# The bias product behind the first group product, and a normalisation in halves around the transposes of the last exponentials

## The chip, the core and the metric

One Trainium2 (trn2) chip, one core. The metric is the device time of one execution in microseconds. The engines run their own queues of instructions and meet only at semaphores: TensorE (PE), VectorE (DVE), ScalarE (ACT), GpSimd (POOL) and SyncE (SP, which here issues DMAs).

## The reference

`x` is 32 x 16 x 16 x 96, float32. With `H = 3` heads of 32 channels and windows of 16 tokens:

```python
def _gn(v, G=32, eps=1e-05):                    # group norm of each image, 3 channels to a group
    g = v.reshape(B_, H_, W_, G, C_ // G)
    m = mean(g, axis=(1, 2, 4)); s = var(g, axis=(1, 2, 4))
    return ((g - m) / sqrt(s + eps)).reshape(v.shape)

xn   = _gn(x)
qkv  = xn @ Wqkv + bqkv
attn = einsum('bgihd,bgjhd->bghij', q * SCALE, k)          # in each window of 16 tokens
bias = rel_table[REL_IDX].reshape(16, 16, H).transpose(2, 0, 1)
attn = softmax(attn + bias, axis=-1)
out  = einsum('bghij,bgjhd->bgihd', attn, v).reshape(B, G, P, D) @ Wm + bm
return x + out
```

## The kernel before

The 8192 tokens are cut into 16 chunks of 512 tokens, two images each. All engines run a software pipeline over steps s = 0 to 19, written out by hand: in step s, chunk s is transposed and its statistics are taken (x to PSUM, `bn_stats`, then the products with `group_avg`), chunk s-1 is normalised and multiplied to q, k and v, chunk s-2 gets its scores and exponentials, chunk s-3 the product of the exponentials with v and its normalisation, chunk s-4 the output product and the store. Each engine has its own `step` function, and the order of the calls there is the order of its queue; an instruction that waits for a semaphore holds everything behind it on its engine.

The names that the change and the prediction touch:

- `bias()` (PE, L701) multiplies `rel_win`, a window of the relative table fetched by an SP DMA (L293), with the one-hot matrix `key_hot`: it writes the bias of one pair of windows into `ps_bias`, a strip of `ps_s`. `copy_bias` (DVE, L514) transposes it into the rows 96 to 127 of `k_bd`, `mask_bias` (POOL, L341) puts -1e30 where two windows would mix, with two selects (L345, L348), and `spread_bias` (DVE, L519, instruction L527) copies the 32x96 table to all 16 pairs of a chunk, once for each of the two buffers of `k_bd`. `scores` (PE, L770) of the first two chunks wait for that.
- In step 0 the rsqrt of chunk 0 is split: DVE forms mean and variance (`first_rstd`, L614), POOL takes the power (L387), DVE multiplies `shift` (L625), and ACT normalises (L455). From step 1 on POOL does all of it (L373 to L384); in step 1 two memsets follow on POOL, of `o_t` (L390) and of the second buffer of `v_bd` (L392).
- `channel_stats` (DVE) is `bn_stats` (L567) twice and three small instructions (L570, L571, L573); `group_means` (L612) reads the group product (PE, L837) and releases POOL.
- In step 1 PE issues: `q_product` (its first half, the bias product, its second half), `group_stats_product` of chunk 1, `v_product`, `k_second_head`; then step 2 begins with chunk 2's transposes (L732).
- The end: steps 17 to 19 have no chunk to load. `normalise` (DVE, L632) divides by the sums of the exponentials, `transpose_o` (L653) transposes for the output product (PE, L765 for chunk 14, L754 for chunk 15), `transpose_exp` (L644) transposes the exponentials for `exp_v` (PE, L822). Chunk 15, the last one, goes in two parts of two blocks each; chunk 14 in one.

Of the kernel before, what the change touches and what calls it, by code (L numbers as in the profile page):

```python
# [30 lines left out]
ALU = mybir.AluOpType  # L31
# [12 lines left out]
def build_preact_window_attention(nc, x, w_qkv, b_qkv, w_m, b_m, rel_table, out):  # L44
    BATCH, HH, WW, C = x.shape
    GROUP_CH = C // 32
    N_REL, H = rel_table.shape
    D = C // H
# [8 lines left out]
    NB = TOK // P  # L57
    PPB = P // PAIR
    PAIRS = TOK // PAIR
    CHUNKS = BATCH * IMG // TOK  # L60
# [7 lines left out]
    with ExitStack() as ctx:  # L68
        def sb(name, shape):
            return ctx.enter_context(nc.sbuf_tensor(name, shape, F32))  # L70
# [4 lines left out]
        def sem(name):  # L75
            return ctx.enter_context(nc.semaphore(name))
# [33 lines left out]
        o_rcp = sb("o_rcp", [C, NB, PPB])  # L110
        o_n = sb("o_n", [C, NB, PPB, D])
# [11 lines left out]
        ps_o = ps_ok[0:C, :, 0:PPB * (D + 1)].rearrange("c b (j e) -> c b j e", e=D + 1)  # L123
# [61 lines left out]
        o_rcp_ready = sem("o_rcp_ready")  # L185
        o_normed = sem("o_normed")
# [313 lines left out]
        def _(dve):  # L500
# [13 lines left out]
            def copy_bias():  # L514

                dve.wait_ge(bias_done, 1)
                nc.vector.transpose(k_bd[C:P, 1, 0, :, :].rearrange("q h k -> q (h k)"), ps_bias).then_inc(bias_copied, 1)

            def spread_bias(par):  # L519

                table = k_bd[C:P, :, :, :, :].rearrange("q s n h k -> q s n (h k)")
                if par == 0:
                    dve.wait_ge(bias_masked, 2)
                else:
                    dve.wait_ge(bias_ready, 1)
                first = table[:, 1 - par, 0:1, :]
                nc.vector.tensor_copy(table[:, par, :, :], first.broadcast_to([PAIR, PAIRS, H * PAIR])).then_inc(bias_ready, 1)  # L527
# [78 lines left out]
            def group_means(st):  # L606
                if st.has(0):

                    dve.wait_ge(group_done, st.n(0))
                    if st.after(-1):  # L610
                        dve.wait_ge(norm_ready, st.n(-1))
                    nc.vector.tensor_reduce(group_stats[:, :, :], g_ps, AX_X, ALU.add).then_inc(group_copied, 1)  # L612

            def first_rstd():  # L614

                neg_mean = group_stats[:, 0, :]
                dve.wait_ge(group_copied, 1)
                nc.vector.tensor_tensor(mean_sq[:, :], neg_mean, neg_mean, ALU.mult).then_inc(first_rstd_steps, 1)
                dve.wait_ge(first_rstd_steps, 1)
                nc.vector.tensor_tensor(var[:, :], group_stats[:, 1, :], mean_sq[:, :], ALU.subtract).then_inc(first_rstd_steps, 1)  # L620
                dve.wait_ge(first_rstd_steps, 2)
                nc.vector.tensor_scalar(var_eps[:, :], var[:, :], 0.0, EPS, ALU.max, ALU.add).then_inc(first_rstd_steps, 1)

                dve.wait_ge(first_rstd_steps, 4)
                nc.vector.tensor_tensor(shift[:, 0, :], neg_mean, rstd[:, 0, :], ALU.mult).then_inc(norm_ready, 1)  # L625

            def normalise(st):
                if st.has(-3):

                    for part, b0, b1 in st.parts(-3):  # L630
                        dve.wait_ge(o_rcp_ready, st.n(-3, part))
                        nc.vector.tensor_tensor(o_n[:, b0:b1, :, :], st.o_ps(-3, part, b0, b1)[:, :, :, 0:D],  # L632
                                                o_rcp[:, b0:b1, :].unsqueeze(3).broadcast_to([C, b1 - b0, PPB, D]),
                                                ALU.mult).then_inc(o_normed, 1)

            def transpose_exp(st):
                if st.has(-2):
                    par = (st.s - 2) % 2

                    if st.after(-4):  # L640
                        dve.wait_ge(pv_done, st.n(-4))
                    for part, b0, b1 in st.parts(-2):
                        dve.wait_ge(exp_ready, st.n(-2, part))
                        nc.vector.transpose(exp_t[:, par, b0:b1, :, :].rearrange("p b h q -> p (b h q)"),  # L644
                                            expd[:, b0 * H:b1 * H, :].rearrange("p g k -> p (g k)")).then_inc(exp_t_ready, 1)
# [10 lines left out]
            def step(st):  # L656
                k_last_head(st)
                if st.at(CHUNKS):
                    spread_v_low(st)
                channel_stats(st)  # L660
                if st.at(1):
                    copy_bias()
                if not st.drains():
                    scores_less_max(st)
                    reciprocals(st)
                    group_means(st)
                    if st.at(1):
                        spread_bias(0)
                    if st.at(0):
                        first_rstd()  # L670
                    if st.at(2):
                        spread_bias(1)
                    normalise(st)
                    transpose_exp(st)
                    if not st.at(CHUNKS):
                        transpose_o(st)
                else:

                    if st.at(CHUNKS + 1):
                        transpose_o(Step(CHUNKS))  # L680
                    reciprocals(st)
                    scores_less_max(st)
                    if st.at(CHUNKS + 1):
                        normalise(st)
                    transpose_exp(st)
                    if st.at(CHUNKS + 2):
                        normalise(st)
                    transpose_o(st)
                    if st.at(STEPS - 1):
                        copy_tail_y(st)  # L690
# [4 lines left out]
        def _(pe):  # L695
# [5 lines left out]
            def bias():  # L701

                pe.wait_ge(rel_loaded, 16)
                pe.wait_ge(pool_consts, 2)
                rel_q = rel_win[:, :, :].rearrange("r y (x h) -> r h (y x)", h=H)
                nc.tensor.matmul(ps_bias.rearrange("k (h w q) -> k h w q", h=H, w=2),
                                 key_hot[:, :, :, :].rearrange("r w y x -> r (w y x)"),
                                 rel_q.unsqueeze(2).broadcast_to([BASES, H, 2, WIN]), start=True, stop=True,
                                 tile_position=(0, C)).then_inc(bias_done, 1)
# [132 lines left out]
            def q_product(st):  # L842
                if st.has(-1):
                    par = (st.s - 1) % 2

                    if st.after(-2):
                        pe.wait_ge(q_ready, st.n(-2))
                    if st.at(1):
                        pe.wait_ge(weights_loaded, 16 * 4)
                        pe.wait_ge(dve_consts, 5)  # L850
                        for half, ready in enumerate((xn_head, xn_ready)):
                            cols = slice(half * IMG, (half + 1) * IMG)
                            pe.wait_ge(ready, 1)
                            last = nc.tensor.matmul(ps_q[:, cols], w_qkv_sb[:, 0:C + D], xn_t[:, par, cols], start=True, stop=True)  # L854
                            if half == 0:
                                bias()
                        last.then_inc(q_done, 1)
                    else:
                        nc.tensor.matmul(ps_q[:, :], w_qkv_sb[:, 0:C + D], xn_t[:, par, :], start=True, stop=True).then_inc(q_done, 1)  # L859
# [15 lines left out]
            def step(st):  # L875
                if st.at(0):
                    transpose_x(st)
                    keep_warm(5)
                    group_stats_product(st)
                    transpose_x(Step(1))  # L880
                    keep_warm(2)
                elif st.at(1):
                    q_product(st)
                    group_stats_product(st)
                    v_product(st)
                    k_second_head(st)
                elif not st.drains():
                    transpose_x(st)
                    output_product(st)
                    scores(st)  # L890
                    k_second_head(st)
                    exp_v(st)
                    group_stats_product(st)
                    q_product(st)
                    v_product(st)
                else:

                    exp_v(st)
                    scores(st)
                    output_product(st)  # L900

            run_steps(step)


# [21 lines left out]
```

## Time and profile before

| | |
|---|---|
| time, median of 3 runs | 106.28 us (106.17 to 106.67) |
| the profiled execution | 106.29 us, its span 104.6 us |
| PE, DVE, ACT, POOL busy | 92%, 87%, 78%, 42% of the span |
| granted TensorE clock | 1.0 throughout |
| chain that ended last | DVE 57%, PE 14%, issue 14%, ACT 11% |

The span runs from the first to the last instruction that the profiler recorded; the rest of the execution's own time lies around it. Busy shares are means over a head of some 20 us, the steady steps and a tail of some 10 us, which have different limits. The chain is followed back from the last instruction, at each step to what released it. In a timeline the bracket at the end gives the idle time in front of an instruction and what ended it; where none stands the engine went on at once or nearly so. Records of one engine can overlap a little, since one instruction begins while the one in front of it drains.

### The profile page before, as it was taken

What the parts mean: (1) busy time and instruction counts of PE and PEld (TensorE: products, weight loads), DVE (VectorE), ACT (ScalarE), POOL (GpSimd) and SP (SyncE); (2) the same over time, 40 slices, a digit from 0 to 9 for tenths busy, and PEclk for the clock granted to TensorE, in tenths of its full rate; (3) what the DMA queues carried; (4) which work ended last, traced back from release to release, by engine and by line L of the source; (5) the groups of instructions that cost most, each with busy time, mean ns of one, the idle gap of its engine ahead of it and who ended that gap; (6) DMA issues with size and microseconds to landing.
All of it is one profiled execution on the core that took longest, in us unless ns stands there. A gap on an engine that the chain in (4) does not pass through costs nothing.

```text
span 104.6 us, 3813 instructions
## 1 busy us (share of the span) xinstructions
PE 96.1 (92%) x1408; PEld 76.8 (73%) x1408; DVE 91.1 (87%) x263; ACT 81.8 (78%) x169; POOL 43.4 (42%) x106
## 2 busy tenths in 40 slices
PE   5978878799999999999999999999999999998990
PEld 4654445778788888888979798888888886866680
DVE  5744899899999999999999999999999999989951
ACT  6954759688797979797979797979797988999530
POOL 6121898150817162635354443536271808030300
PEclk9999999999999999999999999999999999999999
DMA  1660002423253456162445344362635233202034
GB/s 44 165 152 0 0 0 49 110 77 79 64 143 92 106 127 176 39 166 69 114 113 135 81 121 111 77 158 66 152 99 138 62 90 80 79 0 82 3 96 130
DMA packets 19967, 9.53 MB, mean 91 GB/s; under 512 B 18060, under 2 KB 19949, under 8 KB 19949
## 3 DMA queue, kind: packets, MB, share of 16 engines
q1 hardware_dynamic: 19677, 9.19, 35.2%
q8 instruction: 11, 0.18, 0.8%
q10 hardware_dynamic: 272, 0.10, 0.4%
q14 instruction: 7, 0.06, 0.2%
HBM read 3.30 MB, written 3.15 MB: 62 GB/s over the span
## 4 chain that ended last, share of the span: by engine, by line
DVE 57%; PE 14%; issue 14%; ACT 11%; POOL 1%; DVEq 0%; ACTq 0%
DVE chan_parts L567 10%; DVE o_t L653 8%; DVE k_bd L543 7%; DVE shifted L595 7%; DVE row_max L588 7%; DVE o_n L632 5%; DVE k_t L541 4%; PE ps_q L699 3%; ACT v_bd L468 3%; DVE exp_t L644 2%; DVE chan_sq L570 2%; ACT k_bd L494 2%; ACT k_bd L442 2%; DVE chan_stats L571 2%; ACT q_t L495 1%
## 5 line engine op out<-in xcount | busy, mean ns | idle before, releaser
L364 POOL TENSOR_TENSOR y_out<-y_sb,x_in 128x384 f32<-128x384 f32 x14 | 14.0, 999 | 38.3 <-ACT y_sb L432 31.0
L871 PEld LDWEIGHTS ps_v<-w_qkv_sb,xn_t 128*128 128x128 f32 x128 | 16.7, 192 | 7.2 <-issue 7.2
L455 ACT ACTIVATE xn_t<-ps_x,shift,rstd 96x256 f32<-96x256 f32 x31 | 15.7, 555 | 2.0 <-DVE shift L625 1.2
L871 PE MATMUL ps_v<-w_qkv_sb,xn_t 128*128 128x128 f32 x128 | 17.0, 276 | 0.0
L859 PE MATMUL ps_q<-xn_t,w_qkv_sb 128*128 128x512 f32 x30 | 16.9, 645 | 0.0
L799 PE MATMUL ps_ok<-xn_t,w_qkv_sb 128*32 128x512 f32 x32 | 16.7, 605 | 0.1
L481 ACT ACTIVATE expd<-shifted 128x384 f32<-128x384 f32 (+1 forms) x17 | 8.5, 503 | 10.4 <-DVE shifted L595 10.4
L822 PE MATMUL ps_ok<-v_bd,exp_t 128*32 128x132 f32 x360 | 16.6, 277 | 0.0
L787 PE MATMUL ps_s<-k_bd,q_t 128*32 128x96 f32 x496 | 13.5, 248 | 3.0 <-ACT k_bd L442 1.4
L767 PE MATMUL ps_y<-w_m_sb,o_t 128*128 128x96 f32 x112 | 15.2, 279 | 0.2 <-DVE o_t L653 0.2
L787 PEld LDWEIGHTS ps_s<-k_bd,q_t 128*32 128x32 f32 x496 | 10.6, 109 | 5.4 <-issue 5.4
L767 PEld LDWEIGHTS ps_y<-w_m_sb,o_t 128*128 128x128 f32 x112 | 13.6, 191 | 1.0 <-DVE o_t L653 0.4
L822 PEld LDWEIGHTS ps_ok<-v_bd,exp_t 128*32 128x32 f32 x360 | 12.8, 108 | 0.1
L567 DVE BATCH_NORM_STATS2 chan_parts<-ps_x 96x6 f32<-96x256 f32 x31 | 11.8, 418 | 0.7 <-PE ps_x L732 0.2
L382 POOL TENSOR_TENSOR rstd<-var_eps,mhalf_t 96x2 f32<-96x2 f32 x15 | 10.6, 709 | 2.2 <-POOL var_eps L378 2.2
L653 DVE STREAM_TRANSPOSE o_t<-o_n 96x512 f32<-96x512 f32 (+1 forms) x17 | 10.8, 638 | 0.0
L494 ACT COPY k_bd<-ps_q 32x512 f32<-32x512 f32 x16 | 9.3, 579 | 1.8 <-PE ps_q L854 1.4
L543 DVE STREAM_TRANSPOSE k_bd<-ps_v 32x128 f32<-32x128 f32 x32 | 9.9, 309 | 0.7
L632 DVE TENSOR_TENSOR o_n<-ps_ok,o_rcp 96x512 f32<-96x512 f32 x15 | 10.3, 686 | 0.2
L442 ACT COPY k_bd<-k_t 32x128 f32<-32x128 f32 x32 | 9.4, 293 | 1.3 <-DVE k_t L541 0.7
L595 DVE TENSOR_TENSOR shifted<-ps_s,row_max 128x384 f32<-128x384 f32 (+1 forms) x16 | 8.7, 544 | 1.5
L495 ACT ACTIVATE q_t<-ps_q 96x512 f32<-96x512 f32 x16 | 9.5, 592 | 0.2
(97 smaller groups left out, 151.6 us busy)
## 6 DMA issues: line engine op xcount, KB each, us to landing
x_in<-in_x_dram SPq DMA_DIRECT2D x15, 192.0 KB, 2.8
out_dram<-y_out SPq DMA_DIRECT2D x15, 192.0 KB, 2.4
v_bd<-v_sb SPq DMA_DIRECT2D x56, 49.5 KB, 2.0
x_in<-in_x_dram SPq DMA_DIRECT2D x2, 96.0 KB, 2.2
w_qkv_sb<-in_L_conv_Wqkv_dram SPq DMA_DIRECT2D x1, 108.0 KB
out_dram<-y_out ACTq DMA_DIRECT2D x1, 96.0 KB, 1.8
out_dram<-y_out SPq DMA_DIRECT2D x1, 96.0 KB, 1.8
w_m_sb<-in_L_conv_Wm_dram SPq DMA_DIRECT2D x1, 36.0 KB
```

The costliest lines, as they stand in the source:

```text
L455: last = nc.scalar.activation(dst, src, ACT.Identity, bias=shift[:, par, i:i + 1], scale=rstd[:, par, i:i + 1])
L543: last = nc.vector.transpose(k_bd[2 * D:C, par, j::PPB, 2, :], ps_v[j * PAIR:(j + 1) * PAIR, :, 0:D])
L567: last = nc.vector.bn_stats(chan_parts[:, i, :], st.x_bank(0, i)[0:C, i * IMG:(i + 1) * IMG])
L595: nc.vector.tensor_tensor(shifted[:, rows, :], s_ps[part][:, rows, :], row_max[:, rows].unsqueeze(2).broadcast_to([P, (b1 - b0) * H, PAIR] ...
L632: nc.vector.tensor_tensor(o_n[:, b0:b1, :, :], st.o_ps(-3, part, b0, b1)[:, :, :, 0:D], o_rcp[:, b0:b1, :].unsqueeze(3).broadcast_to([C, b ...
L653: nc.vector.transpose(o_t[0:C, par, b0 * P:b1 * P], o_n[:, b0:b1, :, :].rearrange("c b j d -> c (b j d)")).then_inc(o_ready, 1)
L767: last = nc.tensor.matmul(y_ps[:, b * C:(b + 1) * C], o[:, b, :], w_m_sb[:, :], start=True, stop=True)
L787: last = nc.tensor.matmul(pair_s.rearrange("q h k -> q (h k)"), q_t[:, par, n, :], k_bd[:, par, n, :, :].rearrange("r h k -> r (h k)"), st ...
L799: nc.tensor.matmul(ps_k1, w_qkv_sb[:, C + D:C + 2 * D], xn_t[:, par, :], start=True, stop=True, tile_position=(0, C)).then_inc(k1_done, 1)
L822: last = nc.tensor.matmul(st.o_ps(-3, part, b0, b1)[h * D:(h + 1) * D, b - b0, :, :], exp_t[:, par, b, h, :], v_bd[:, par, :, b, h, :], st ...
L859: nc.tensor.matmul(ps_q[:, :], w_qkv_sb[:, 0:C + D], xn_t[:, par, :], start=True, stop=True).then_inc(q_done, 1)
L871: last = nc.tensor.matmul(ps_v[:, b, :], xn_t[:, par, b * P:(b + 1) * P], w_qkv_sb[:, 2 * C - D:3 * C], start=True, stop=True)
```

## The change

The bias product moves on PE from step 1, between the halves of chunk 0's q product, to step 0, behind chunk 0's group product and in front of chunk 1's transposes. `copy_bias` moves on DVE from step 1 into `first_rstd`, between `var_eps` and the wait for POOL's power. `mask_bias` keeps its place in POOL's code, behind the power, where it waits for that copy. `spread_bias(0)` moves ahead of `group_means` of step 1. In step 17 chunk 14's normalisation is issued as two instructions of two blocks each, the first in front of the two transposes of chunk 15's exponentials, the second behind them; only the second signals `o_normed`.

```diff
@@ first_rstd (DVE)
                 nc.vector.tensor_scalar(var_eps[:, :], var[:, :], 0.0, EPS, ALU.max, ALU.add).then_inc(first_rstd_steps, 1)
 
+                copy_bias()
                 dve.wait_ge(first_rstd_steps, 4)
                 nc.vector.tensor_tensor(shift[:, 0, :], neg_mean, rstd[:, 0, :], ALU.mult).then_inc(norm_ready, 1)
@@ DVE
+            def normalise_half(st, half):
+
+                blocks = slice(half * NB // 2, (half + 1) * NB // 2)
+                dve.wait_ge(o_rcp_ready, st.n(-3))
+                last = nc.vector.tensor_tensor(o_n[:, blocks, :, :], ps_o[:, blocks, :, 0:D],
+                                               o_rcp[:, blocks, :].unsqueeze(3).broadcast_to([C, NB // 2, PPB, D]), ALU.mult)
+                if half == 1:
+                    last.then_inc(o_normed, 1)
@@ step (DVE)
                 channel_stats(st)
-                if st.at(1):
-                    copy_bias()
                 if not st.drains():
                     scores_less_max(st)
                     reciprocals(st)
-                    group_means(st)
                     if st.at(1):
                         spread_bias(0)
+                    group_means(st)
                     if st.at(0):
                         first_rstd()
@@ step (DVE), the draining steps
                     if st.at(CHUNKS + 1):
-                        normalise(st)
+                        normalise_half(st, 0)
                     transpose_exp(st)
+                    if st.at(CHUNKS + 1):
+                        normalise_half(st, 1)
                     if st.at(CHUNKS + 2):
                         normalise(st)
                     transpose_o(st)
@@ q_product (PE)
                             last = nc.tensor.matmul(ps_q[:, cols], w_qkv_sb[:, 0:C + D], xn_t[:, par, cols], start=True, stop=True)
-                            if half == 0:
-                                bias()
                         last.then_inc(q_done, 1)
@@ step (PE), step 0
                     group_stats_product(st)
+                    bias()
                     transpose_x(Step(1))
                     keep_warm(2)
```

## Rows read from the trace of the kernel before

**Rows 1.** The page, part 1: busy us, share of the span, instructions.

```profile
PE 96.1 (92%) x1408; PEld 76.8 (73%) x1408; DVE 91.1 (87%) x263; ACT 81.8 (78%) x169; POOL 43.4 (42%) x106
```

**Rows 2.** A steady stretch: length; busy PE, PEld, DVE, ACT, POOL (instructions); clock, DMA.

```profile
47.10:52.57 5.47, 5.41 (x87) 4.55 (x89) 5.21 (x17) 4.63 (x11) 2.46 (x6) 1.00 0.39 92
```

**Rows 3.** The chain that ended last, head: start us, us, what.

```profile
8.97 0.36 PE ps_s L706 x2
...
12.81 0.77 DVE chan_parts L567 x2
...
14.43 0.57 DVE row_max L588
```

**Rows 4.** Timeline of the head, PE: start us, us, instruction [idle before].

```profile
5.72 1.30 PE L730 MATMUL ps_x<-ident,x_in 128*96 128x128 f32 x8
...
9.89 0.24 PE L837 MATMUL ps_y<-chan_stats,group_avg 96*32 96x8 f32 x6
...
13.50 0.87 PE L787 MATMUL ps_s<-k_bd,q_t 128*32 128x96 f32 x32 [0.73 <-ACT k_bd L411]
```

**Rows 5.** Timeline of the head, DVE.

```profile
7.41 0.16 DVE L625 TENSOR_TENSOR shift<-group_stats,rstd 96x2 f32<-96x2 f32 x1 [0.82 <-POOL rstd L387]
...
8.46 0.16 DVE L573 SCALAR_TENSOR_TENSOR chan_stats<-chan_parts,chan_sq 96x4 f32<-96x4 f32 x1
...
9.37 0.29 DVE L517 STREAM_TRANSPOSE k_bd<-ps_s 32x96 f32<-32x96 f32 x1 [0.75 <-PE ps_s L706]
...
10.19 0.16 DVE L612 TENSOR_REDUCE group_stats<-ps_y 96x4 f32<-96x8 f32 x1 [0.53 <-PE ps_y L837]
...
10.60 0.96 DVE L527 COPY k_bd<-k_bd 32x1536 f32<-32x1536 f32 x1 [0.24 <-POOL k_bd L348]
...
13.60 0.16 DVE L570 TENSOR_TENSOR chan_sq<-chan_parts 96x4 f32<-96x4 f32 x1
13.68 0.73 DVE L571 TENSOR_SCALAR chan_stats<-chan_parts 96x4 f32<-96x4 f32 x1
```

**Rows 6.** Timeline of the head, POOL.

```profile
6.67 0.70 POOL L387 TENSOR_TENSOR rstd<-var_eps,mhalf_t 96x2 f32<-96x2 f32 x1 [3.58 <-DVE var_eps L622]
9.81 0.31 POOL L345 TENSOR_SCALAR_AFFINE_SELECT k_bd<-k_bd 32x96 f32<-32x96 f32 x1 [2.44 <-DVE k_bd L517]
...
10.65 0.96 POOL L373 TENSOR_TENSOR mean_sq<-group_stats 96x2 f32<-96x2 f32 x1
...
13.44 0.95 POOL L390 MEMSET o_t<- 32x1024 f32 x1
14.44 1.42 POOL L392 MEMSET v_bd<- 128x1584 f32 x1
```

**Rows 7.** One line of the code, L373: duration ns min/median/max, first and last start.

```profile
L373 POOL TENSOR_TENSOR mean_sq<-group_stats x15: 186/191/957, 10.7 to 87.1; 96x2 f32<-96x2 f32 x15
```

**Rows 8.** The chain that ended last, tail.

```profile
98.11 0.65 PE ps_q L822 x12
...
99.21 1.06 PE ps_s L765 x8
```

**Rows 9.** Timeline of the tail, DVE and ACT.

```profile
96.98 0.62 ACT L481 ACTIVATE expd<-shifted 128x192 f32<-128x192 f32 x2
97.00 0.68 DVE L632 TENSOR_TENSOR o_n<-ps_ok,o_rcp 96x512 f32<-96x512 f32 x1
...
97.89 0.33 DVE L644 STREAM_TRANSPOSE exp_t<-expd 128x192 f32<-128x192 f32 x1
...
98.15 0.66 DVE L653 STREAM_TRANSPOSE o_t<-o_n 96x512 f32<-96x512 f32 x1
...
99.67 0.41 DVE L632 TENSOR_TENSOR o_n<-ps_v,o_rcp 96x256 f32<-96x256 f32 x1
```

**Rows 10.** Head: SP's issue behind rel_win; a stretch as rows 2, DMA share 0.04.

```profile
2.73 0.40 SPq L268 DMA_DIRECT2D x_in<-in_x_dram  x1
...
7.50:8.00 0.50, 0.00 (x0) 0.00 (x0) 0.50 (x3) 0.40 (x1) 0.00 (x0) 1.00 0.04 10
```

## The prediction

> **What bounds the kernel now.** I read the profile's page first, then busy time by stage, then the chain that ended last in order of time, then the timelines of the two ends. The page says that PE is busy 92% of the span, DVE 87%, ACT 78% [rows 1]; the share alone does not tell which of them sets the pace. The stage table does: in a steady step of 5.47 us DVE works 5.21 us and has 17 instructions [rows 2], and the chain runs through DVE instruction after instruction. PE's 5.41 us there is modelled busy time of a pipelined engine. So whatever DVE is late by, once the steady steps begin, comes out at the end; work off DVE in the middle is worth nothing, and the change touches none of it. It touches the two ends.
>
> In the head the chain runs on PE from the first half of chunk 0's q product through the bias product, the second half, group product 1, v and k, to chunk 2's transposes, then on DVE through chunk 2's statistics into chunk 0's row maximum at 14.43 [rows 3], and on to its exponentials on ACT. The bias product stands in that chain with 0.36 us. Two things end just before 14.43: the scores of chunk 0, at 13.50 + 0.87 = 14.37 [rows 4], and chan_stats L571 at 13.68 + 0.73 = 14.41 [rows 5]. A step that takes only one of them away gains hardly anything.
>
> L571 is the row to understand. It has 96x4 elements, as L570 in front of it, which took 0.16. It ends at 14.41, just behind the end of POOL's memset of o_t, 13.44 + 0.95 = 14.39 [rows 6]. The same picture with the roles exchanged: POOL's mean_sq took 0.96 where its median is 191 ns [rows 7]; it started 0.05 behind DVE's copy L527 (10.60, 0.96) and ended 0.05 behind it [rows 5, 6]. So some DVE and POOL instructions exclude each other for a whole instruction. L570, under the same memset, was not held.
>
> In the tail the chain goes exp_v of chunk 15 on PE (98.11), then chunk 14's output product from 99.21, then chunk 15's [rows 8].
>
> **The head, part by part.** The bias product costs 0.36 us on PE and leaves the chain there [rows 3]. In its new place it delays chunk 1's transposes, 5.72 + 1.30 = 7.02 [rows 4], to 7.38. Chunk 1's bn_stats comes behind shift on DVE, and shift ends at 7.57 [rows 5], so this is free by about 0.1; PE itself has nothing due until 8.3. Price on the path: nothing; without that cover at most 0.36.
>
> copy_bias (0.29) now sits on DVE in front of shift of chunk 0. It adds a wait for the bias product, there at about 5.8 + 0.36 = 6.15; behind it in DVE's queue are shift and chunk 1's bn_stats, and ACT waits for shift. DVE idles there for POOL's rstd until 6.67 + 0.70 = 7.37 [rows 6], and the copy is over by about 6.9. Free by 0.45 us.
>
> mask_bias (two selects, 0.31 each) moves on POOL's queue from 9.81 to directly behind rstd, to about 7.4 to 8.2, since what it waits for is there. spread_bias(0), L527, then runs behind L573 of chunk 1, 8.46 + 0.16 = 8.62, and ends near 9.6 [rows 5]. It is now queued in front of group_means. Group product 1 ended at 9.89 + 0.24 = 10.13 [rows 4] and comes 0.36 earlier, 9.77; L612 follows at 9.83 instead of 10.19. So the copy is covered by 0.15 us. SP's queue issues what it issued, in the same order.
>
> Two gains follow. DVE is free at 10.0 instead of 11.56, so chunk 0's k transposes run when v is done, some 0.6 earlier, and ACT's copies with them; the scores, which waited 0.73 for ACT [rows 4], then follow PE's own transposes, and end near 13.45 instead of 14.37. And POOL's mean_sq no longer meets the copy: it starts at 9.99 + 0.08 = 10.07 and takes 0.19, ending at 10.26 instead of 11.61, so everything behind it on POOL is 1.35 earlier: the o_t memset starts at 12.09 and ends at 13.04, the v_bd memset runs from 13.09 to 14.51 [rows 6].
>
> What is late next? L571 stands on the PE path, which moves by only 0.36: chunk 2's bn_stats from 12.81 to 12.45, L570 to 13.24, L571 to 13.32 [rows 3, 5]. That falls not into the o_t memset, as before, but 0.23 us into the v_bd memset, which is longer. By the L571 row it then ends 0.02 behind it, at 14.53, and row_max starts at 14.55 instead of 14.43. The head would come out **0.12 us later**, although two of its three limits move by nearly a us. ACT's exponentials follow row_max as before and ACT works its queue in order, so the 0.12 is carried into the steady steps. Bounds: below, L571 not held, row_max right behind the scores at about 13.6, -0.8; above, L571 asking just as the v_bd memset begins and an extra 0.31 from the rival on the selects, below, +0.43.
>
> The Trainium skill, SBUF — State Buffer, "Who interferes with whom", says that VectorE and GpSimd share a pair of ports as an exclusive lock: a tensor_scalar or copy from SBUF to SBUF in a two-port mode and a GpSimd instruction exclude each other for the whole instruction, and who issues first has it. The rows of L571 and mean_sq agree [rows 5 to 7]. It speaks against this change, as the v_bd memset would have the ports first; a sum that lets L571 run freely gives -0.8, by the lock +0.12.
>
> **The tail.** Now chunk 14's normalisation (97.00, 0.68) stands in front of both exponential transposes; the second begins at 97.89 [rows 9]. In halves (0.37 to 0.41, as chunk 15's, [rows 9] show the longer) the first transpose starts near 97.37, the second near 97.65, when its exponentials are there, ACT's pair ending at 97.60 [rows 9]. Exp_v of chunk 15 could start 0.24 earlier, at 97.87, when PE's preceding product ends, and end at 98.97 instead of 99.21. But the second half, from 97.90 to 98.30, now stands between the transposes and chunk 14's o_t: 98.34 to 99.00, later than 98.15 + 0.66 = 98.81 [rows 9]. The output product of chunk 14 waits for o_t, so it starts at 99.07 to 99.13 instead of 99.21 [rows 8]. PE then has its products back to back to the end. Gain 0.08; bounds -0.24 (o_t as before) and +0.11 (halves of 0.41 with no overlap). I take -0.08, as the halves' own rows give it. The wait on o_normed moves to the second half; behind it are o_t and chunk 15's reciprocals, with PE waiting.
>
> **Sum.** The profiled execution took 106.29 us, span 104.6 plus 1.69 outside, 0.01 over the median 106.28; I let the 1.69 stand. 106.29 + 0.12 - 0.08 = 106.33, say **106.35**.
>
> **The rivals.**
> *The selects hold shift.* L345 is queued right behind rstd, with its wait already met, and shift of chunk 0 starts at 7.41, 0.04 behind rstd. If the select reaches memory first and excludes shift, shift ends some 0.12 later (0.02 behind the select) up to 0.31 (a whole select). The head moves with it, memsets and L571 alike. For: POOL's next instruction usually starts at once. Against: L570 ran untouched under a memset, so not every pair excludes [rows 5, 6]. 106.45, up to 106.65. The Trainium skill, SBUF — State Buffer, "Who interferes with whom", states such a rule for a VectorE instruction with two SBUF inputs against a GpSimd one that reads SBUF, but not against one that only writes; no run here shows a pair of the first kind.
>
> *L571 slips past the memsets.* If it asks 0.25 us earlier against POOL than I add up, it is served between the two. Then row_max starts 0.8 earlier; behind it, q and v of chunk 1 on PE move by 0.6 to 0.8. 106.29 - 0.7 - 0.08 = 105.5. For: 0.23 us is little on a path of 3.5. Against: both paths leave from the same group product and both are added from measured rows.
>
> *The bias arrives late* (slower). bias now stands in front of chunk 1's transposes on PE, copy_bias in front of shift on DVE, and both wait for rel_win from memory. From a landing after 6.55 (0.86 before 7.41: product, copy and hand-overs) each us goes into the path; over 7.1 it is slower by more than 0.5%. The trace has no landing for rel_win; DMA traffic of the head is down to a share of 0.04 by 7.5 to 8.0 [rows 10], so at worst +1, 107.3. Against: x of chunk 1 was issued behind it on the same queue at 2.73 [rows 10], and its transposes ran at 5.72 without a wait.
>
> *The change does nothing*: mask_bias or the copy comes late, L612 is held behind the copy, head and tail cancel, 106.3.
>
> **How the numbers follow.** L571 held, shift free: 0.44, 106.35. Shift held too: 0.25, 106.45. L571 free: 0.19, 105.5. Late bias: 0.06, 107.3. Nothing: 0.06. A measurement of this kernel can tell about 0.5% (0.53 us) from no change. Faster by more takes L571 free and part of the unknown bounds: 0.21; slower 0.07; between 0.72. Range 105.4 to 106.75: it takes in L571 free and shift held and leaves the late bias out; the first two cases alone span 106.1 to 106.65.
>
> **What would show it.** Right: L527 before L612, mean_sq of 0.19 us at 10.1, v_bd memset near 13.1, L571 of about 1.2 us ending at its end, row_max near 14.55, in the tail o_t of chunk 14 near 99.0 and its product near 99.1. Wrong: L571 of 0.16 us and row_max near 13.6; shift of more than 0.16; DVE waiting in front of copy_bias.

## The result and the profile after

The changed kernel takes **105.96 us** in the median of 9 runs (105.65 to 106.06), the kernel before in the same runs 106.30 (106.08 to 106.67): a ratio of 0.9959, 95% interval 0.9950 to 0.9968. It is 0.34 us faster, where 0.06 us slower was forecast. The profiled execution took 106.05 us, with a span of 104.3.

Timeline of the head of the changed kernel, DVE (to be read against [rows 5]):

```profile
6.63 0.29 DVE L517 STREAM_TRANSPOSE k_bd<-ps_s 32x96 f32<-32x96 f32 x1
7.42 0.16 DVE L626 TENSOR_TENSOR shift<-group_stats,rstd 96x2 f32<-96x2 f32 x1 [0.50 <-POOL rstd L387]
7.61 0.76 DVE L567 BATCH_NORM_STATS2 chan_parts<-ps_x 96x6 f32<-96x256 f32 x2
...
8.78 0.96 DVE L527 COPY k_bd<-k_bd 32x1536 f32<-32x1536 f32 x1
9.77 0.16 DVE L612 TENSOR_REDUCE group_stats<-ps_y 96x4 f32<-96x8 f32 x1
...
13.13 1.43 DVE L571 TENSOR_SCALAR chan_stats<-chan_parts 96x4 f32<-96x4 f32 x1
13.25 1.32 DVE L573 SCALAR_TENSOR_TENSOR chan_stats<-chan_parts,chan_sq 96x4 f32<-96x4 f32 x1
13.55 1.01 DVE L588 TENSOR_REDUCE row_max<-ps_s 128x12 f32<-128x384 f32 x1
14.63 0.56 DVE L595 TENSOR_TENSOR shifted<-ps_s,row_max 128x384 f32<-128x384 f32 x1
```

The same head, POOL (against [rows 6]):

```profile
7.45 0.32 POOL L345 TENSOR_SCALAR_AFFINE_SELECT k_bd<-k_bd 32x96 f32<-32x96 f32 x1
...
10.09 0.19 POOL L373 TENSOR_TENSOR mean_sq<-group_stats 96x2 f32<-96x2 f32 x1 [1.87 <-DVE group_stats L612]
...
12.12 0.95 POOL L390 MEMSET o_t<- 32x1024 f32 x1
13.12 1.42 POOL L392 MEMSET v_bd<- 128x1584 f32 x1
```

And PE (against [rows 4]):

```profile
8.31 1.10 PE L864 MATMUL ps_q<-xn_t,w_qkv_sb 128*128 128x256 f32 x4 [0.88 <-ACT xn_t L455]
9.35 0.24 PE L847 MATMUL ps_y<-chan_stats,group_avg 96*32 96x8 f32 x6
...
12.63 0.87 PE L797 MATMUL ps_s<-k_bd,q_t 128*32 128x96 f32 x32 [0.41 <-ACT k_bd L411]
```

Nearly all of the forecast stands in these rows: the copy before L612, mean_sq of 0.19 at 10.09, the memsets at 12.12 and 13.12, the scores done at 13.50, and L571 caught by the v_bd memset for 1.43 us. What is different is the row below it. row_max did not wait for L571 to be over: its record begins at 13.55, right behind the scores, and ends at 14.56, with the hold. So shifted, the subtraction of the maximum that the exponentials wait for, starts at 14.63. Before, row_max could not begin until 14.43 [rows 3] and shifted started at 15.02. That is the gain of the head, 0.39 us, in place of a loss of 0.12. The same rows of the kernel before, DVE:

```profile
13.79 0.62 DVE L573 SCALAR_TENSOR_TENSOR chan_stats<-chan_parts,chan_sq 96x4 f32<-96x4 f32 x1
14.43 0.56 DVE L588 TENSOR_REDUCE row_max<-ps_s 128x12 f32<-128x384 f32 x1
15.02 0.56 DVE L595 TENSOR_TENSOR shifted<-ps_s,row_max 128x384 f32<-128x384 f32 x1
```

L573 stands right behind L571 in the queue. In both kernels it began 0.11 to 0.12 us behind L571, as when nothing is held, and ended within 0.01 us of it: 13.79 + 0.62 = 14.41 before, 13.25 + 1.32 = 14.57 after.

Timeline of the tail of the changed kernel, DVE and PE (against [rows 8, 9]):

```profile
96.68 0.41 DVE L641 TENSOR_TENSOR o_n<-ps_ok,o_rcp 96x256 f32<-96x256 f32 x1
...
97.66 0.65 PE L832 MATMUL ps_q<-v_bd,exp_t 128*32 128x132 f32 x12
97.69 0.38 DVE L641 TENSOR_TENSOR o_n<-ps_ok,o_rcp 96x256 f32<-96x256 f32 x1
...
98.11 0.71 DVE L663 STREAM_TRANSPOSE o_t<-o_n 96x512 f32<-96x512 f32 x1
...
98.87 1.13 PE L775 MATMUL ps_s<-w_m_sb,o_t 128*128 128x96 f32 x8
```

The head's gain arrives here as 0.32 us (96.68 against 97.00 [rows 9]). From there to the start of chunk 14's output product it takes 98.87 - 96.68 = 2.19 us; before it was 2.14 (the product's first record is at 99.14; the chain counts it from 99.21, where PE's preceding product ends [rows 8]). exp_v of chunk 15 does start earlier, as forecast, and the product behind it now waits for o_t.

### The profile page after: what moved, and what is told of

It is laid out like the page before. It is cut to its first block, busy times and chain, and to the rows that moved or that the text cites. A ratio compares the mean times of both kernels' runs of the same rounds, so it can differ in the third digit from the quotient of the medians.

```text
span 104.3 us, 3814 instructions
## 1 busy us (share of the span) xinstructions
PE 95.7 (92%) x1408; PEld 76.8 (74%) x1408; DVE 91.3 (88%) x264; ACT 81.9 (79%) x169; POOL 42.8 (41%) x106
## 4 chain that ended last, share of the span: by engine, by line
DVE 55%; PE 27%; issue 11%; ACT 3%; POOL 1%; DVEq 0%
DVE o_t L663 8%; DVE chan_parts L567 8%; DVE shifted L595 7%; DVE k_bd L543 7%; DVE row_max L588 6%; DVE o_n L633 4%; PE ps_v L879 4%; PE ps_q L709 3%; DVE k_t L541 3%; PE ps_s L797 3%; PE ps_q L867 3%; PE ps_y L777 3%; DVE exp_t L654 2%; PE ps_ok L832 2%; DVE chan_stats L571 2%
## 5 line engine op out<-in xcount | busy, mean ns | idle before, releaser
L633 DVE TENSOR_TENSOR o_n<-ps_ok,o_rcp 96x512 f32<-96x512 f32 x14 | 9.6, 687 | 0.2
L588 DVE TENSOR_REDUCE row_max<-ps_s 128x12 f32<-128x384 f32 (+1 forms) x16 | 9.2, 574 | 0.6 <-PE ps_s L797 0.4
```

Source lines behind the costliest of these rows:

```text
L588: nc.vector.tensor_reduce(row_max[:, rows], s_ps[part][:, rows, :], AX_X, ALU.max).then_inc(max_ready, 1)
```

## The experiments

Each kernel was timed beside the kernel before on the same chip; the table gives the median and the ratio of the runs. The kernel before had medians of 106.30 to 106.38 us in these series, so small differences are read from the ratios. after_long ran once.

| kernel | us | ratio to before | 95% interval |
|---|---|---|---|
| the change | 105.96 | 0.9959 | 0.9950 to 0.9968 |
| head_only | 105.88 | 0.9958 | 0.9941 to 0.9975 |
| tail_only | 106.41 | 1.0005 | 0.9991 to 1.0018 |
| after_stt | 105.68 | 0.9935 | 0.9914 to 0.9956 |
| before_stt | 106.37 | 0.9994 | 0.9979 to 1.0009 |
| after_swap | 105.48 | 0.9910 | 0.9890 to 0.9931 |
| means_first | 105.77 | 0.9931 | 0.9912 to 0.9950 |
| after_long | 107.92 | one run | |
| best | 105.23 | 0.9884 | 0.9865 to 0.9903 |
| pe_only | 105.70 | 0.9934 | 0.9915 to 0.9952 |
| before_otail | 106.22 | 0.9981 | 0.9969 to 0.9992 |

**Which end gains? head_only and tail_only.** head_only is the change with its tail undone:

```diff
-                        normalise_half(st, 0)
+                        normalise(st)
                     transpose_exp(st)
-                    if st.at(CHUNKS + 1):
-                        normalise_half(st, 1)
```

> The change without the halves of chunk 14's normalisation. Theory A (the gain is the head's: chunk 0's row_max runs while L571 is held under the v_bd memset, so shifted starts 0.39 us earlier, and the halves in the tail are worth nothing): 0.3 to 0.4 us under before, 105.9 to 106.0, the time of the change or a little below it. Rival B (the gain is the tail's, where exp_v of chunk 15 starts 0.45 us earlier): the time of before, 106.3.

tail_only is the reverse edit of the kernel before.

> The kernel before with the halves of chunk 14's normalisation alone. Theory A: within 0.1 us of before, 106.2 to 106.4, because chunk 14's output product waits for a later o_t. Rival B: about 106.0.

head_only has the whole gain, tail_only none: its interval holds 1. In tail_only the tail's rows repeat those of the change. Timeline of its tail:

```profile
96.99 0.41 DVE L640 TENSOR_TENSOR o_n<-ps_ok,o_rcp 96x256 f32<-96x256 f32 x1
...
98.42 0.71 DVE L662 STREAM_TRANSPOSE o_t<-o_n 96x512 f32<-96x512 f32 x1
...
99.18 0.97 PEld L776 LDWEIGHTS ps_s<-w_m_sb,o_t 128*128 128x128 f32 x8 [0.39 <-DVE o_t L662]
```

PE's weight load idles 0.39 us until o_t is there: 99.18 - 96.99 = 2.19 us, as in the change. Rival B is out.

**Is it the hold of L571? after_stt and before_stt.** The minus sign of the group means is formed in another kind of instruction, the one that L573 uses, with the same values:

```diff
-                    nc.vector.tensor_scalar(chan_stats[:, :, 0, :], parts[:, :, 1, :], -1.0, None, ALU.mult)
+                    nc.vector.scalar_tensor_tensor(out=chan_stats[:, :, 0, :], in0=parts[:, :, 1, :], scalar=-2.0,
+                                                   in1=parts[:, :, 1, :], op0=ALU.mult, op1=ALU.add)
```

> The change, with L571 (times -1, a tensor_scalar) written as a scalar_tensor_tensor of the same values (-2 x + x). Theory A (L571 is held by the memset, and row_max ends with the hold): L571 takes 0.16 us, row_max runs from 13.55 to 14.1 and shifted starts near 14.15 instead of 14.63; 0.3 to 0.45 us under the change, 105.5 to 105.65. Rival C (the head is by now bound by PE or ACT and the hold is covered): the time of the change, 105.95.

> The kernel before, with the same rewriting of L571. Theory A (two limits ended at 14.4 together, the hold and chunk 0's scores): L571 takes 0.16 us, row_max still starts at 14.4, 106.2 to 106.3. Rival D (the hold alone set the head): row_max about 0.5 us earlier, 105.8.

In the change L571 is no longer held. Timeline of the head of after_stt, POOL and DVE:

```profile
13.25 0.15 DVE L571 SCALAR_TENSOR_TENSOR chan_stats<-chan_parts 96x4 f32<-96x4 f32 x1
13.31 1.42 POOL L392 MEMSET v_bd<- 128x1584 f32 x1
...
13.67 0.56 DVE L589 TENSOR_REDUCE row_max<-ps_s 128x12 f32<-128x384 f32 x1
14.26 0.56 DVE L596 TENSOR_TENSOR shifted<-ps_s,row_max 128x384 f32<-128x384 f32 x1
```

row_max runs its own 0.56 us under the v_bd memset, and shifted starts at 14.26; this execution is some 0.12 us late from its start on, so that is 14.14 in the other's time, as expected. 0.28 us under the change is just short of what was expected (0.3 to 0.45), and the two intervals overlap a little; after_swap, below, is clear of the change. In this execution L571 came 0.06 us ahead of the v_bd memset, so its row alone does not show that the new form runs under it. The kernel best, below, has the same rewriting, and there the instruction (L572) came 0.02 us behind the start of the memset. Timeline of the head of best, POOL and DVE:

```profile
13.03 1.42 POOL L393 MEMSET v_bd<- 128x1584 f32 x1
13.05 0.15 DVE L572 SCALAR_TENSOR_TENSOR chan_stats<-chan_parts 96x4 f32<-96x4 f32 x1
```

The kernel before gains nothing by the same edit: there row_max starts when the scores are done. Timeline of before_stt, whose head runs 0.17 us late:

```profile
13.86 0.15 DVE L571 SCALAR_TENSOR_TENSOR chan_stats<-chan_parts 96x4 f32<-96x4 f32 x1
...
14.64 0.56 DVE L589 TENSOR_REDUCE row_max<-ps_s 128x12 f32<-128x384 f32 x1 [0.51 <-PE ps_s L788]
```

L571 stands in the midst of the o_t memset there (13.62 to 14.57) and takes 0.15 us. So before the change the scores alone set the start of row_max, and rival D is out. The hold ended at the same time, but it was no second limit of the same kind: as the changed kernel's rows show, it bounds the end of row_max, which was at 14.43 + 0.56 = 14.99, 0.58 us behind the end of the hold at 14.41. In the change the scores are early and the hold is the limit; rival C does not fit these rows, and after_swap rules it out by the time as well.

**Does row_max run under the hold? after_long.** A memset of twice the length stands in front of the v_bd memset:

```diff
+        dummy = sb("long_t", [P, 2 * PPB * NB * H * (D + 1)])
...
+                    nc.gpsimd.memset(dummy[:, :], 0.0).then_inc(pool_zeroed, 1)
+                    pool.wait_ge(pool_zeroed, 2)
                     nc.gpsimd.memset(v_bd[:, 1, :, :, :, :].rearrange("p j b h e -> p (j b h e)"), 0.0).then_inc(pool_zeroed, 1)
```

> The change with a memset of twice the length (128x3168, about 2.84 us) on POOL in front of the v_bd memset, into a tensor that nothing reads. Theory A (row_max runs while L571 is held, and only its end waits): L571 and row_max end together near 15.98, shifted starts near 16.05, row_max's record is 2.4 us long. Rival F (row_max runs only when L571 is free, and the change gained elsewhere): row_max ends 0.55 us behind L571 and shifted starts near 16.55.

Timeline of its head, POOL and DVE:

```profile
13.11 2.74 POOL L393 MEMSET long_t<- 128x3168 f32 x1
...
13.13 2.74 DVE L574 TENSOR_SCALAR chan_stats<-chan_parts 96x4 f32<-96x4 f32 x1
...
13.58 2.30 DVE L591 TENSOR_REDUCE row_max<-ps_s 128x12 f32<-128x384 f32 x1
15.94 0.56 DVE L598 TENSOR_TENSOR shifted<-ps_s,row_max 128x384 f32<-128x384 f32 x1
```

The held instruction ends at 13.13 + 2.74 = 15.87, row_max at 13.58 + 2.30 = 15.88, and shifted starts at 15.94, not at 16.55. Nearly twice the hold, and row_max still ends with it: rival F is out. A row_max that had to start behind the hold would need its 0.56 us after it. The time of this one run is 1.96 us over the change, more than the 1.31 us by which shifted is late; of the rest, 0.59 us is the next copy of the bias table, which took 1.55 us instead of 0.96 beside the v_bd memset that now came later.

**How long is the hold? after_swap and means_first.** after_swap exchanges the two memsets (PE's wait in step 4 then counts to 2):

```diff
-                    nc.gpsimd.memset(o_t[C:P, :, :], 1.0).then_inc(pool_zeroed, 1)
-                    pool.wait_ge(pool_zeroed, 1)
                     nc.gpsimd.memset(v_bd[:, 1, :, :, :, :].rearrange("p j b h e -> p (j b h e)"), 0.0).then_inc(pool_zeroed, 1)
+                    pool.wait_ge(pool_zeroed, 1)
+                    nc.gpsimd.memset(o_t[C:P, :, :], 1.0).then_inc(pool_zeroed, 1)
```

> The change with POOL's two memsets of step 1 exchanged: v_bd's 1.42 us first, o_t's 0.95 us behind it. Theory A (L571 is held by whichever memset runs when it comes, at 13.13, and row_max waits only for its end): the v_bd memset runs from 12.1 to 13.55, L571 ends there, row_max starts near 13.55 and ends at 14.1, shifted starts near 14.15 instead of 14.63; 0.3 to 0.4 us under the change. Rival C (PE or ACT bound the head): the time of the change.

Timeline of its head, POOL and DVE:

```profile
11.99 1.42 POOL L390 MEMSET v_bd<- 128x1584 f32 x1
...
13.14 0.29 DVE L571 TENSOR_SCALAR chan_stats<-chan_parts 96x4 f32<-96x4 f32 x1
...
13.56 0.56 DVE L588 TENSOR_REDUCE row_max<-ps_s 128x12 f32<-128x384 f32 x1
14.15 0.56 DVE L595 TENSOR_TENSOR shifted<-ps_s,row_max 128x384 f32<-128x384 f32 x1
```

No instruction was added or taken away, and the kernel is 0.48 us under the change, with intervals that stand apart. L571 comes at the same time, meets only the end of the v_bd memset (11.99 + 1.42 = 13.41), and is held 0.13 us. It ended at 13.43, not at 13.55 as expected, because the memset started 0.13 earlier than the o_t memset had.

means_first undoes one part of the change on DVE:

```diff
+                    group_means(st)
                     if st.at(1):
                         spread_bias(0)
-                    group_means(st)
```

> The change with group_means of step 1 back in front of spread_bias(0). mean_sq on POOL meets the copy L527 again and both memsets come some 0.6 us later. Theory A: L571 then comes at 13.1 under the o_t memset and is held only to about 13.65, so shifted starts near 14.2; 0.2 to 0.4 us under the change, although POOL is later throughout. Rival E (the earlier POOL chain, that is chunk 1's normalisation, is what the change gained): 0.2 to 0.4 us over the change.

Timeline of its head, POOL and DVE:

```profile
10.11 0.88 POOL L373 TENSOR_TENSOR mean_sq<-group_stats 96x2 f32<-96x2 f32 x1 [1.75 <-DVE group_stats L612]
...
12.80 0.95 POOL L390 MEMSET o_t<- 32x1024 f32 x1
...
13.28 0.50 DVE L571 TENSOR_SCALAR chan_stats<-chan_parts 96x4 f32<-96x4 f32 x1
...
14.40 0.56 DVE L595 TENSOR_TENSOR shifted<-ps_s,row_max 128x384 f32<-128x384 f32 x1
```

POOL's memsets start 0.7 us later, 0.15 of which is this execution's late start, and the kernel is not slower for it: 0.19 us under the change by the medians, though the two intervals touch. Rival E is out: the earlier POOL chain was no gain, it put the longer memset under L571.

The hold delays chunk 2's statistics too, and with them PE's group product. That is not what sets the time here: the product started at 14.59 before and at 14.63 in the change, later, and the change is faster all the same, by about as much as its shifted is earlier.

**Which part of the head? pe_only.** The bias product alone is moved:

```diff
-                            if half == 0:
-                                bias()
...
                     group_stats_product(st)
+                    bias()
                     transpose_x(Step(1))
```

> The kernel before with the bias product moved on PE alone, to step 0; copy_bias, group_means and spread_bias stay where they were on DVE, and the tail too. Theory A (the gain is PE's: group product, v, k and chunk 2's transposes come 0.55 us earlier; mean_sq met by the copy keeps the o_t memset under L571, whose hold is the shorter): like the change with group_means first, chunk 0's row_max is free near 13.8 and shifted starts near 14.4; 105.7 to 105.9. Rival H (the moves on DVE carry the gain): within 0.1 us of before, 106.3.

Timeline of its head, DVE:

```profile
8.65 0.29 DVE L517 STREAM_TRANSPOSE k_bd<-ps_s 32x96 f32<-32x96 f32 x1
...
9.88 0.96 DVE L527 COPY k_bd<-k_bd 32x1536 f32<-32x1536 f32 x1
...
14.33 0.56 DVE L595 TENSOR_TENSOR shifted<-ps_s,row_max 128x384 f32<-128x384 f32 x1
```

105.70 us, as means_first: the move on PE carries the gain. Rival H is out. The rows add how: the bias is there earlier for its readers, copy_bias (8.65 instead of 9.37) and the copy L527 (9.88 instead of 10.60 [rows 5]), both by 0.72 us; chunk 0's k transposes stand right behind that copy in both kernels (10.87 instead of 11.59), and shifted comes 0.69 us earlier (14.33 instead of 15.02). PE's own 0.54 us are not the whole of it. What the change does on DVE adds nothing as it stands: the scores end another 0.18 us earlier (13.50 against 12.81 + 0.87 = 13.68), but the longer memset then falls on L571.

**What would the tail give? best and before_otail.** best is after_stt with chunk 14's o_t in halves too, the first in front of the second half of the normalisation, and PE waiting for each:

```diff
                     if st.at(CHUNKS + 1):
+                        transpose_o_half(st, 0)
                         normalise_half(st, 1)
+                        transpose_o_half(st, 1)
...
+                    if st.x_stays(-4):
+                        pe.wait_ge(o_half, 2)
...
+                            if b == NB // 2:
+                                pe.wait_ge(o_ready, st.n(-4))
                             last = nc.tensor.matmul(y_14_ps[:, b * C:(b + 1) * C], o[:, b, :], w_m_sb[:, :], start=False, stop=b == NB - 1)
```

> The change with L571 as a scalar_tensor_tensor, and in the tail chunk 14's o_t in halves too, the first between the transposes of the exponentials and the second half of the normalisation, so that the output product of chunk 14 can start on two blocks. Theory A (the tail is bound by o_t of chunk 14, 98.11 + 0.71, in front of its product): the product starts 0.15 to 0.2 us earlier against the last exp_v; 105.4 to 105.55. Rival G (the tail is bound by PE's own sequence whatever o_t does): the time of the change with L571 rewritten alone, 105.65.

before_otail is the same tail on the kernel before, whose head it keeps:

> The kernel before with chunk 14's normalisation and its o_t both in halves in the tail. Theory A (halves alone moved the limit from exp_v to o_t; with o_t in halves PE is the limit again): from the start of chunk 14's normalisation to the start of its output product 2.01 us instead of 2.14; 0.1 to 0.15 us under before, 106.2 to 106.3. Rival G: no difference to the halves of the normalisation alone, 106.4.

Timeline of the tail of best:

```profile
95.99 0.41 DVE L643 TENSOR_TENSOR o_n<-ps_ok,o_rcp 96x256 f32<-96x256 f32 x1
...
97.00 0.40 DVE L655 STREAM_TRANSPOSE o_t<-o_n 96x256 f32<-96x256 f32 x1
...
98.00 1.13 PE L795 MATMUL ps_s<-w_m_sb,o_t 128*128 128x96 f32 x8
```

It takes 2.01 us from the normalisation to the product, in before_otail as well (97.10 to 99.11), against 2.14 before and 2.19 in the change. before_otail is 0.12 us under before by the medians, and its interval lies below 1, where that of tail_only does not. Rival G is out. best, at 0.9884, beats both kernels; it came out lower than the 105.4 to 105.55 that were expected, and how its gain over after_stt splits between the tail's 0.2 us and the spread of the runs is left open.

## Why the prediction was wrong

- **What bounds the head: half right.** The scores bounded it, and before_stt shows that taking the hold alone away gives nothing. But the hold that ended beside them was not a second limit with the same end: it had 0.58 us to spare. So "a step that takes only one of them away gains hardly anything" fails too: the change took the scores away by 0.87 us, the hold ended 0.15 us later than before, and the head gained 0.39.
- **The bias product's price on PE: mis-sized.** 0.36 us was its piece of the chain; the group product moved from 9.89 to 9.35, by 0.54. The two halves of chunk 0's q product now take 1.10 us together, where they and the bias took from 8.30 to 9.96. In pe_only, where nothing else moves, L612 came at 9.63 instead of 10.19. The piece of the chain was not all that the bias cost. The scores ended at 13.50, near the 13.45 forecast, but by luck: they were to follow PE's own transposes and still waited 0.41 us for ACT, which PE's earlier start made up for.
- **The covers: two right, one wrong.** shift started at 7.42 against 7.41, copy_bias ended at 6.92, and bias on PE cost nothing in its new place (in pe_only chunk 1's bn_stats start at 7.48, as before). The 0.15 us over the copy L527 were not there: it ended at 9.74, the group product was done at 9.59, and L612 waited for the copy, until 9.77; in pe_only it came at 9.63.
- **The order on POOL: right, the times partly by luck.** mean_sq took 0.19, the memsets came 0.03 us from the forecast times. But L612 was 0.06 us earlier than forecast, and mean_sq began 0.16 us behind its end, where 0.08 was taken.
- **L571 into the v_bd memset: right, by luck of the margin.** It was forecast to come 0.23 us behind the memset's start and came 0.01 behind it, since PE had moved further. It ended at 14.56; 14.53 was forecast.
- **"row_max starts at 14.55": wrong, and this decides the sign.** I took the queue behind a held instruction to stand still. In the change row_max began at 13.55 and ended with the hold, so only what is left of the hold counts, not the hold and row_max one behind the other. Before, row_max waited for the scores, which came only 0.04 us ahead of the end of the hold. The trace of before did have a row that speaks against the standing queue, and I passed over it: L573, ready behind the held L571, began at 13.79 and ended with it at 14.41. It is an instruction of 0.16 us, so it leaves open whether 0.56 us of work fits under a hold. That should have gone in as an unknown, with 0 and 0.56 us as its ends; the lower end gives shifted 0.4 us earlier, which is what came.
- **The tail: wrong in sign, small.** -0.08 was forecast, +0.05 measured. I took 0.37 us for the first half and 0.66 for o_t; they took 0.41 and 0.71. And I counted from 99.21, where the chain starts the product, while its first record before is at 99.14: 0.07 of the 0.08 were in that. The upper bound, +0.11, held it.
- **The rivals.** The selects did not hold shift: it took 0.16 us at 7.42, and the first select, from 7.45, ran beside it for 0.32. Both inputs of shift lie in SBUF and the select reads SBUF; the rule of the Trainium skill that the prediction cites beside this rival does not show in this pair, which overlaps for 0.13 us. The bias did not come late. L571 did not slip past, though by 0.01 us only, and after_stt measured what that would have been worth, 105.68 against the 105.5 worked out.

The sum as it came: -0.39 in the head, of which 0.32 reached the tail, +0.05 there, -0.27 at the last copy (101.92 to 101.65); the medians of 9 runs differ by 0.34.

The Trainium skill, SBUF — State Buffer, "Who interferes with whom", on which the hold was weighed, says of the loser of the lock that it fully blocks, and of a VectorE instruction with at most one SBUF input outside the two-port modes that it does not contend. The rows agree with both: L571 was blocked for the memset's length, and row_max, which reads PSUM, ran meanwhile. The same section has a VectorE instruction with two SBUF inputs exempt from a GpSimd one that only writes; L571 in that form took 0.15 us under the same memset in best.

## What to carry to other kernels

An instruction that is held by another engine's long one need not stop the whole queue behind it: here the two that followed started and hid under the hold, so add up when each follower is ready, not the durations one behind the other. Before moving work earlier, look at what the moved chain will then stand beside: here the order of two memsets decided whether the sensitive instruction met the last 0.27 us of one or the whole of it, and exchanging two lines was worth more (0.48 us) than the whole change (0.34). And where a step in a tail is split so that its consumer can start earlier, split all that stands between them; a half that is followed by a whole only moves the wait.

## What the runs showed of the hardware that was not expected

- A DVE instruction ready behind a held one begins its record before the hold is over, and the two end together: holds of 1.43 and 2.74 us, ends at most 0.01 us apart, against 0.56 us for the same row_max when nothing is held.
- A minus sign written as a tensor_scalar took up to 2.74 us beside a POOL memset (after_long), and as a scalar_tensor_tensor 0.15 (best, before_stt).
- With copy_bias in front of shift, chunk 1's bn_stats started at 7.61, when shift was over; in the kernel before, without it, at 7.48, while shift still ran. The 0.13 us made the copy L527 end at 9.74, so L612 waited for it and not for the group product. In pe_only, with the bias moved and copy_bias not, bn_stats started at 7.48, so it is not the move on PE that delays them. The Trainium skill, VectorE: DVE Perf Modes, "Two Vector instructions with no wait between them", in its model, lets an instruction start under its predecessor only if its read begins in the same quarter of the partitions as that of the last reader of that memory; copy_bias reads the last quarter of PSUM and bn_stats begin in the first, which fits, but no run here tried that rule apart.
